# Two of a tile's eight spread chunks go from VectorE to ScalarE and GpSimd

## The chip, the cores and the metric

The kernel runs on one core of a Trainium2 chip. The metric is the device time of one execution in microseconds (us), as the median of several runs. One execution was also recorded by the hardware profiler, and all rows below come from it. PE is TensorE, DVE is VectorE, ACT is ScalarE, POOL is GpSimd.

## The reference

2304 tokens (64 images of 36 patches) of width 256 pass through a patch embedding, a gated scan with an MLP, and a layer of 4096 small experts of which each token uses 64 (8 heads, 8 each). The change is in the last part, cut to this:

```python
q = jnp.einsum('bnd,de->bne', x, w_q)              # then batch-normalised, split in 2 x 8 heads
sim = jnp.einsum('pbnhd,hkpd->pbnhk', q, keys)     # 2 x 8 x 64 key scores per token
sx, ix = top_k(sim[0], 8); sy, iy = top_k(sim[1], 8)
scores, pk = top_k(all pair sums of sx and sy, 8)  # 8 experts per head
indices = take_along_axis(ix * 64 + iy, pk)
h = gelu_new(einsum('bnd,bnhkd->bnhk', x, down_embed[indices]))
h = softmax(scores) * h
out = einsum('bnhk,bnhkd->bnd', h, up_embed[indices])
```

The kernel gathers nothing. It computes the gelu of every token with all 4096 experts, multiplies it by a dense matrix of weights that is zero except at a token's 64 experts, and multiplies the result with the whole up table.

## The kernel before

Until about 330 us the first part runs (two halves of three blocks of 384 tokens); the change does not touch it. Then come 18 tiles of 128 tokens, two to a block (r = 0 and r = 1), nine blocks. Blocks 1 to 6 run in a hardware loop with two blocks in its body. Every engine has its program written out by hand, and runs it strictly in order; semaphores couple them.

For one tile, with its lines:

- `sim` (L853, PE) scores the keys; `top_keys` and `top_pairs` (L1147 to L1189, DVE) choose the experts; `exps_step` (L488, L491, POOL) raises e to the scores; `weights` (L1208 to L1211, DVE) normalises them; `turn_picks` (L862, PE) transposes the choices and `copy_turned` (L586, ACT) copies them out of PSUM.
- `hots` (L1223 to L1243, DVE) builds one-hot matrices from them in SBUF. The first statement after the wait for `copy_turned` is L1223, the last is L1243, which lets PE begin to spread.
- `spread` (L877, L879, PE) multiplies one-hot by weighted one-hot. It gives the dense 128 x 4096 matrix of weights in eight chunks of 128 x 512, which alternate between PSUM banks 2 and 3. A chunk may only begin when the chunk two before it has been read out of the same bank. After every second chunk one matmul of an earlier `up` is put in.
- `products` (L1253, DVE) multiplies each chunk into the gelus `acts` in SBUF.
- `up` (L892, PE) multiplies `acts` with the up table; it begins when all eight products of the tile are done. `final` (L1259, DVE) adds the residual.
- `down` (L778, PE) and `gelus` (L602, ACT) make the gelus of the block that comes next.

`split_features` cuts the features of a later block into two f16 parts: ACT writes the first (L596), POOL the second (L496). Once, in block 0, `split_table` does the same to the second half of the down table in 16 steps that go back and forth between ACT (L622, L628) and POOL (L504); PE's `down` of block 2 waits for the last of them, and on POOL the `split_features` of block 2 and `exps_step(2)` are queued behind it.

The functions that the diff touches, with the profile's line numbers:

Of the kernel before, what the change touches and what calls it, by code (L numbers as in the profile page):

```python
# [6 lines left out]
ALU = mybir.AluOpType  # L7
ACT = mybir.ActivationFunctionType
# [6 lines left out]
P = 128  # L15
# [16 lines left out]
EA, EB = 128, 32  # L32
GB = 2
GT = GB * P
NBLK = TOKENS // GT
# [7 lines left out]
BQ = EB // 2  # L43
PAIRS = P // 2
PCH = PAIRS // 2
X_SCALE = 2.0 ** 11

W_SCALE = 2.0 ** 15
# [42 lines left out]
def vit_tower_kernel(nc, t):  # L91
    ctx = ExitStack()
    with ctx:
        def sem(name):
            return ctx.enter_context(nc.semaphore(name))
# [5 lines left out]
        ps = ctx.enter_context(nc.psum_tensor("ps", [P, 8, 512], F32))  # L101
# [14 lines left out]
        def carve(*shape, dt=F32):  # L116
            n = int(np.prod(shape)) // (2 if dt == F16 else 1)
            v = arena[:, at[0]:at[0] + n]
            at[0] += n
            assert at[0] <= ARENA, at[0]  # L120
            if dt != F32:
                v = v.bitcast(dt)
            if len(shape) == 2:
                v = v.rearrange("p (a b) -> p a b", a=shape[0])
            elif len(shape) == 3:
                v = v.rearrange("p (a b c) -> p a b c", a=shape[0], b=shape[1])
            elif len(shape) == 4:
                v = v.rearrange("p (a b c d) -> p a b c d", a=shape[0], b=shape[1], c=shape[2])
            return v
# [37 lines left out]
        up_w = carve(EB, DIM)  # L167
        feat_parts = [carve(2, DC * GT, dt=F16)]
        res_row = [carve(DIM)]
        assert at[0] <= acts_at  # L170
        at[0] = acts_at
        acts = carve(2, EB, GT)
# [135 lines left out]
        s_a = sem("acts_ready")  # L308
# [6 lines left out]
        s_vf = sem("turned_free")  # L315
        s_oh = sem("onehots_ready")
        s_g = sem("spread_ready")
        s_gf = sem("spread_free")
        s_o = sem("expert_out_ready")
        s_of = sem("expert_out_free")  # L320
        s_st = [sem("stored0"), sem("stored1")]
# [91 lines left out]
        def _(pool):  # L413
# [30 lines left out]
            with pool.Fori(0, HALVES) as hf:  # L444
# [16 lines left out]
                for kind, k in ROW_STEPS:  # L461
# [3 lines left out]
                    elif kind == "C":  # L465
# [3 lines left out]
                        a = resid[:, k]  # L469
# [16 lines left out]
            def exps_step(T):  # L486
                pool.wait_ge(s_ex, T + 1)
                pool.tensor_tensor(exps_in[:, :].rearrange("p (h k) -> p h k", h=HEADS), score[:, :, :],  # L488
                                   score[:, :, 0:1].to_broadcast([P, HEADS, TOPK]), ALU.subtract).then_inc(s_em, 1)
                pool.wait_ge(s_em, T + 1)  # L490
                pool.tensor_tensor(exps[:, :], row_exp[:, :], exps_in[:, :], ALU.pow).then_inc(s_e, 1)  # L491

            def split_features(i, par):

                pool.wait_ge(s_fhi, i)
                pool.tensor_tensor(feat_parts[par][:, 1, :], feat2[:, par].rearrange("p c n -> p (c n)"),  # L496
                                   feat_parts[par][:, 0, :], ALU.subtract).then_inc(s_fsplit, 1)
# [9 lines left out]
            split_features(1, 1)  # L507
            exps_step(0)
            exps_step(1)
            with pool.Fori(SPLIT_FIRST, BQ) as q:  # L510
                split_table(q)
            split_features(2, 0)
# [1 line left out]
            exps_step(3)  # L514
            with pool.Fori(1, NBLK - 2, 2) as i:
                for n in range(2):
                    split_features(i + n + 2, 1 - n)
                    exps_step(2 * (i + n) + 2)
                    exps_step(2 * (i + n) + 3)
            exps_step(TILES - 2)  # L520
            exps_step(TILES - 1)


        @block.scalar
        def _(act):
# [13 lines left out]
            with act.Fori(0, HALVES) as hf:  # L539
                for kind, k in STEPS:  # L540
                    if kind in ("tG", "tM"):

                        g, n = (0, COLS_USE[kind, k]) if kind == "tG" else (2, COLS_USE[kind, k])
# [6 lines left out]
                    elif kind == "G":  # L550

                        act.wait_ge(s_state, hf * BPH + k + 1)
                        for n in range(3 * DC):
                            g, e = n // DC, n % DC
# [26 lines left out]
            def copy_turned(T):  # L581

                act.wait_ge(s_v, T + 1)
                for m in range(2):
                    p0 = m * PAIRS
                    ins = nc.scalar.activation(  # L586
                        turned[p0:p0 + PAIRS, :, :, :],
                        ps[p0:p0 + PAIRS, 6, 0:3 * P].rearrange("p (c n) -> p c n", c=3)[:, :, p0:p0 + PAIRS]
                        .unsqueeze(3).to_broadcast([PAIRS, 3, PAIRS, 2]),
                        ACT.Copy)  # L590
                ins.then_inc(s_tv, 1)

            def split_features(i, par, loads):

                act.wait_ge(s_f2[par], loads)
                nc.scalar.activation(feat_parts[par][:, 0, :], feat2[:, par].rearrange("p c n -> p (c n)"),  # L596
                                     ACT.Copy).then_inc(s_fhi, 1)

            def gelus(i, par, first, end, scale):
                for q in range(first, end):  # L600
                    act.wait_ge(s_d, 16 * i + q + 1)
                    nc.scalar.activation(acts[:, par, 2 * q:2 * q + 2, :],  # L602
                                         ps[:, q % 2, :].rearrange("p (b n) -> p b n", b=2),
                                         ACT.Gelu_apprx_tanh, scale=scale).then_inc(s_a, 1)


            act.wait_ge(s_cen, HALVES * BPH)
            gelus(0, 0, 0, BQ, 1.0 / X_SCALE)

# [26 lines left out]
            gelus(1, 1, SPLIT_FIRST, TURN_FIRST, 1.0 / X_SCALE)  # L636
            copy_turned(0)
            gelus(1, 1, TURN_FIRST, BQ, 1.0 / X_SCALE)
            copy_turned(1)
            with act.Fori(SPLIT_FIRST, BQ) as q:  # L640
                split_table(q)
            split_features(2, 0, 32)
# [2 lines left out]
            gelus(2, 0, TURN_AT, AHEAD, back)  # L645

            def full_block(i, par, loads):
                copy_turned(2 * i + 1)
                if loads is not None:
                    split_features(i + 2, par, loads)  # L650
                gelus(i + 1, 1 - par, AHEAD, AHEAD + TURN_AT, back)
                copy_turned(2 * i + 2)
                gelus(i + 1, 1 - par, AHEAD + TURN_AT, BQ, back)
                if loads is not None:
                    gelus(i + 2, par, 0, AHEAD, back)

            with act.Fori(1, NBLK - 2, 2) as i:
                for n in range(2):
                    full_block(i + n, 1 - n, i * 8 + (24 if n == 0 else 40))
            full_block(NBLK - 2, 1, None)  # L660
            copy_turned(TILES - 1)


        @block.tensor
        def _(pe):
# [175 lines left out]

            pe.sem_inc(s_simf, 1)
            pe.sem_inc(s_vf, 1)
            pe.sem_inc(s_gf, 2)
            pe.sem_inc(s_of, 2)

            def sim(i, par, tiles):
# [18 lines left out]
            def spread(i, r, between=None):  # L866

                for ch in range(PAIRS // 8):  # L870
                    if ch == 0:
                        pe.wait_ge(s_oh, 2 * i + r + 1)
                    pe.wait_ge(s_gf, (2 * i + r) * 8 + ch + 1)
                    for p in range(8):
                        tt = ch * 8 + p
                        o = ps[:, 2 + ch % 2, p * 2 * EB:(p + 1) * 2 * EB]
                        nc.tensor.matmul(o, hot_a[:, tt, :], hot_b_hi[:, tt, :],  # L877
                                         start=True, stop=False)
                        ins = nc.tensor.matmul(o, hot_a[:, tt, :], hot_b_lo[:, tt, :],  # L879
                                               start=False, stop=True)  # L880
                    ins.then_inc(s_g, 1)
                    if between and ch % 2:
                        up(*between[:3], between[3] + ch // 2, between[3] + ch // 2 + 1)

            def up(i, par, r, first, end):
                if first == 0:

                    pe.wait_ge(s_gf, (2 * i + r) * 8 + 8 + 2)

                    pe.wait_ge(s_of, 2 * i + r + 2)  # L890
                for b in range(first, end):
                    ins = nc.tensor.matmul(ps[:, 7, r * DIM:(r + 1) * DIM], acts[:, par, b, r * P:(r + 1) * P],  # L892
                                           up_w[:, b, :], start=(b == 0), stop=(b == EB - 1))
                if end == EB:
                    ins.then_inc(s_o, 1)
# [63 lines left out]
        def _(dve):  # L959
# [15 lines left out]
            with dve.Fori(0, HALVES) as hf:  # L975
# [30 lines left out]
                for kind, k in ROW_STEPS:  # L1006
# [10 lines left out]
                    elif kind == "G":  # L1017

                        dve.wait_ge(s_outf, hf * OUT_USES + OUT_USE[kind, k] + 3 * DC + OB)
                        a, b, c = gates[:, 0], gates[:, 1], gates[:, 2]  # L1020
# [97 lines left out]
            with dve.Fori(0, SPLIT_FIRST) as q:  # L1118
                dve.wait_ge(s_d, q + 1)
                for n in range(2):  # L1120
                    b = q * 2 + n
# [123 lines left out]
            def products(i, par, r):  # L1245

                dve.wait_ge(s_a, 16 * i + 16 + 2)
                for ch in range(PAIRS // 8):
                    dve.wait_ge(s_g, (2 * i + r) * 8 + ch + 1)
                    a = acts[:, par, :, r * P:(r + 1) * P].rearrange("p b (m t) -> p m b t", m=2)[  # L1250
                        :, :, :, ch * 8:(ch + 1) * 8]
                    g = ps[:, 2 + ch % 2, :].rearrange("p (t m b) -> p m b t", m=2, b=EB)
                    V.tensor_tensor(a, a, g, ALU.mult).then_inc(s_gf, 1)  # L1253
# [18 lines left out]
            lk, n = linker(start_chain)  # L1272
# [37 lines left out]
            with dve.Fori(1, NBLK - 2, 2) as i:  # L1310
                lk, n = linker((i - 1) * (2 * per_tile) + pre)
# [3 lines left out]
            lk, n = linker(pre + (NBLK - 3) * 2 * per_tile)  # L1315
# [3 lines left out]
            lk, n = linker(pre)  # L1319
# [61 lines left out]
```

## Time and profile before

| what | us |
|---|---|
| median of 3 runs | 981.55 (979.26 to 981.9) |
| the profiled execution, its own time | 979.85 |
| its span, first to last instruction | 978.0 |
| PE, DVE, POOL, ACT busy in the span | 892.9, 723.4, 290.6, 210.6 |

A busy share says little here: PE and DVE hand work to each other several times per tile, so what matters is which of them the other waits for at each hand-over, and for how long.

### The profile page before, as it was taken

How to read it: one execution, taken by the hardware profiler on the slowest of the kernel's cores; microseconds unless marked ns; L12 is line 12 of the kernel's file. 1: busy time of each engine (PE TensorE's matmuls, PEld its weight loads, DVE VectorE, ACT ScalarE, POOL GpSimd, SP SyncE). 2: the span in 40 equal slices, each digit the busy share in tenths (PEclk: the TensorE clock that was granted, in tenths of full speed). 3: DMA queues.
4: the chain of work that ended last, by engine and by line, in shares of the span. 5: the costliest groups of instructions: out<-in, count | busy, mean ns of one | idle time of the engine just before them, and what ended most of it. 6: DMA issues, size and time to landing. Idle time of an engine off the chain costs nothing.

```text
span 978.0 us, 17652 instructions
## 1 busy us (share of the span) xinstructions
PE 892.9 (91%) x6518; PEld 717.4 (73%) x6518; DVE 723.4 (74%) x2379; ACT 210.6 (22%) x356; POOL 290.6 (30%) x115
## 2 busy tenths in 40 slices
PE   7989999899989976976999998998998999999788
PEld 5657788577778766755687786887887886886677
DVE  2763316534335698988999997998988998999982
ACT  0342312433212231330021040040040140220200
POOL 0123021122201046581171351350441531711700
PEclk9999999999999997997999999999999999999989
DMA  9800110000050400000000000000000000000000
GB/s 346 369 1 0 49 49 0 0 0 20 28 178 1 194 1 2 11 1 22 12 1 23 13 2 23 13 1 23 12 4 23 12 7 18 12 12 12 1 12 12
DMA packets 13954, 37.18 MB, mean 38 GB/s; under 512 B 1840, under 2 KB 10672, under 8 KB 12592
## 3 DMA queue, kind: packets, MB, share of 16 engines
q1 hardware_dynamic: 12864, 35.66, 9.8%
q8 instruction: 53, 0.87, 0.4%
q10 hardware_dynamic: 1008, 0.42, 0.2%
q14 instruction: 29, 0.24, 0.1%
HBM read 28.99 MB, written 7.08 MB: 37 GB/s over the span
## 4 chain that ended last, share of the span: by engine, by line
PE 63%; DVE 19%; issue 10%; POOL 4%; ACT 2%; DMA 0%; POOLq 0%; ACTq 0%; SPq 0%; DVEq 0%
PE ps L892 15%; PE ps L778 13%; PE ps L731 10%; PE ps L749 7%; PE ps L877 4%; PE ps L879 3%; DVE arena L1242 3%; PE ps L790 3%; DVE arena L1240 3%; DVE arena L1243 3%; PE ps L853 2%; DVE arena L1241 2%; POOL down_w L504 2%; PE ps L710 2%; PE ps L818 1%
## 5 line engine op out<-in xcount | busy, mean ns | idle before, releaser
L892 PE MATMUL ps<-arena 128*128 128x256 f32 x1152 | 272.4, 387 | 5.5 <-DVE arena L1259 4.7
L892 PEld LDWEIGHTS ps<-arena 128*128 128x128 f32 x1152 | 213.5, 192 | 33.8 <-DVE arena L1253 7.1
L491 POOL TENSOR_TENSOR exps<-row_exp,exps_in 128x64 f32<-128x64 f32 x18 | 189.8, 10547 | 1.4
L778 PE MATMUL ps<-arena,down_w 128*128 128x256 f16 x1440 | 163.0, 274 | 0.0
L778 PEld LDWEIGHTS ps<-arena,down_w 128*128 128x128 f16 x1440 | 141.8, 98 | 22.9 <-issue 5.1
L602 ACT ACTIVATE arena<-ps,act_scale 128x512 f32<-128x512 f32 x120 | 82.4, 687 | 331.1 <-PE ps L778 330.5
L877 PE MATMUL ps<-arena 128*128 128x64 f16 x1152 | 88.4, 201 | 51.4 <-DVE arena L1243 41.4
L877 PEld LDWEIGHTS ps<-arena 128*128 128x128 f16 x1152 | 79.5, 103 | 69.9 <-issue 36.1
L1253 DVE TENSOR_TENSOR arena<-arena,ps 128x512 f32<-128x512 f32 x144 | 93.3, 684 | 32.2 <-PE ps L879 31.4
L731 PE MATMUL ps<-arena 128*128 128x384 f32 x336 | 111.4, 487 | 4.4 <-ACT arena L556 4.4
L731 PEld LDWEIGHTS ps<-arena 128*128 128x128 f32 x336 | 62.6, 190 | 47.1 <-ACT arena L556 6.8
L879 PE MATMUL ps<-arena 128*128 128x64 f16 x1152 | 88.2, 200 | 0.0
L879 PEld LDWEIGHTS ps<-arena 128*128 128x128 f16 x1152 | 79.3, 103 | 2.6 <-issue 1.4
L1241 DVE TENSOR_TENSOR arena<-iota_row,turned 128x8192 f16<-128x8192 f16 x18 | 80.0, 4444 | 0.6
L442 POOL TENSOR_TENSOR rstd<-var_eps,neg_half 128x3 f32<-128x3 f32 x24 | 20.5, 853 | 185.3 <-DVE var_eps L995 185.1
L488 POOL TENSOR_TENSOR exps_in<-score 128x64 f32<-128x64 f32 x18 | 5.4, 302 | 220.3 <-DVE spare L965 220.3
L749 PE MATMUL ps<-arena 128*128 128x256 f32 x288 | 63.7, 381 | 1.5 <-ACT arena L579 1.1
L853 PE MATMUL ps<-w_sim,feat 128*128 128x512 f32 x144 | 64.9, 593 | 0.1
L496 POOL TENSOR_TENSOR arena<-feat,arena 128x512 f16<-128x512 f32 x8 | 19.0, 2380 | 152.7 <-ACT arena L596 152.7
L749 PEld LDWEIGHTS ps<-arena 128*128 128x128 f32 x288 | 54.2, 190 | 9.9 <-ACT arena L579 1.5
L1159 DVE FIND_INDEX8 top_i<-top_v,arena 128x8 uint16<-128x64 f32 x288 | 56.4, 218 | 0.0
L710 PE MATMUL ps<-arena 128*128 128x256 f32 x216 | 48.9, 388 | 4.4 <-DMA arena<-in_patches 4.4
(128 smaller groups left out, 1017.4 us busy)
## 6 DMA issues: line engine op xcount, KB each, us to landing
arena<-in_patches SPq DMA_DIRECT2D x4, 1152.0 KB, 13.6
down_w<-in_down SPq DMA_DIRECT2D x1, 4096.0 KB, 32.0
arena<-in_up SPq DMA_DIRECT2D x1, 4096.0 KB, 12.2
arena<-in_patches SPq DMA_DIRECT2D x6, 384.0 KB, 15.3
resid_dram<-arena SPq DMA_DIRECT2D x6, 384.0 KB, 2.6
feat_dram<-arena SPq DMA_DIRECT2D x6, 384.0 KB, 2.8
feat<-feat_dram SPq DMA_DIRECT2D x9, 256.0 KB, 3.1
arena<-resid_dram SPq DMA_DIRECT2D x18, 128.0 KB, 2.1
```

The costliest lines, as they stand in the source:

```text
L491: pool.tensor_tensor(exps[:, :], row_exp[:, :], exps_in[:, :], ALU.pow).then_inc(s_e, 1)
L602: nc.scalar.activation(acts[:, par, 2 * q:2 * q + 2, :], ps[:, q % 2, :].rearrange("p (b n) -> p b n", b=2), ACT.Gelu_apprx_tanh, scale=sc ...
L710: ins = nc.tensor.matmul(row_slot(j), patches[:, k, j, c, :], w_tok[:, c, :], start=(c == 0), stop=(c == KC - 1))
L731: ins = nc.tensor.matmul(out_slot(OUT_USE[kind, k] + n), w, cols[:, n_c % 2, c, :], start=(c == 0), stop=(c == DC - 1))
L749: ins = nc.tensor.matmul(row_slot(j), hidden[:, n, j * P:(j + 1) * P], w_mlp2[:, n, :], start=(n == 0), stop=(n == HC - 1))
L778: ins = nc.tensor.matmul(ps[:, q % 2, b * GT:(b + 1) * GT], down_parts[:, 2 * q + b, w, c * EA:(c + 1) * EA], feat_parts[par][:, x, c * GT ...
L853: ins = nc.tensor.matmul(ps[:, 4 + n, :], feat2[:, par, c, r * P:(r + 1) * P], w_sim[:, c, n * 512:(n + 1) * 512], start=(c == 0), stop=(c ...
L877: nc.tensor.matmul(o, hot_a[:, tt, :], hot_b_hi[:, tt, :], start=True, stop=False)
L879: ins = nc.tensor.matmul(o, hot_a[:, tt, :], hot_b_lo[:, tt, :], start=False, stop=True)
L892: ins = nc.tensor.matmul(ps[:, 7, r * DIM:(r + 1) * DIM], acts[:, par, b, r * P:(r + 1) * P], up_w[:, b, :], start=(b == 0), stop=(b == EB ...
L1241: V.tensor_tensor(pairwise(hot_a), places_row(iota_row, EA), of_pick(at_a, EA), ALU.is_equal)
L1253: V.tensor_tensor(a, a, g, ALU.mult).then_inc(s_gf, 1)
```

## The change

Chunks 1 and 4 of each tile (`SIDE`) are no longer multiplied on DVE. ACT copies such a chunk from its PSUM bank into a buffer of its own in SBUF (`copy_spread`), and POOL multiplies the buffer into `acts` (a new `products` on POOL). PE may reuse the bank when ACT's copy is done, and `up` waits for DVE's six and POOL's two products. The copies and products stand at fixed places in the programs of ACT and POOL.

```diff
+SIDE = (1, 4)
+MAIN = tuple(ch for ch in range(PAIRS // 8) if ch not in SIDE)
...
+        spread_copy = carve(2, 512)
...
 # POOL
+            def products(i, par, r):
+                pool.wait_ge(s_a, 16 * i + 16 + 2)
+                for n, ch in enumerate(SIDE):
+                    pool.wait_ge(s_gc, (2 * i + r) * 2 + n + 1)
+                    a = acts[:, par, :, r * P:(r + 1) * P].rearrange("p b (m t) -> p m b t", m=2)[
+                        :, :, :, ch * 8:(ch + 1) * 8]
+                    g = spread_copy[:, n, :].rearrange("p (t m b) -> p m b t", m=2, b=EB)
+                    pool.tensor_tensor(a, a, g, ALU.mult).then_inc(s_gp, 1)
...
             exps_step(0)
             exps_step(1)
+            products(0, 0, 0)
+            products(0, 0, 1)
             with pool.Fori(SPLIT_FIRST, BQ) as q:
                 split_table(q)
...
                 for n in range(2):
+                    products(i + n, 1 - n, 0)
+                    products(i + n, 1 - n, 1)
                     split_features(i + n + 2, 1 - n)
                     exps_step(2 * (i + n) + 2)
                     exps_step(2 * (i + n) + 3)
...
 # ACT
+            def copy_spread(i, r):
+                for n, ch in enumerate(SIDE):
+                    act.wait_ge(s_g, (2 * i + r) * 8 + ch + 1)
+                    act.wait_ge(s_gp, (2 * i + r) * 2 + n + 1)
+                    nc.scalar.activation(spread_copy[:, n, :], ps[:, 2 + ch % 2, :], ACT.Copy).then_inc(s_gc, 1)
...
             gelus(1, 1, TURN_FIRST, BQ, 1.0 / X_SCALE)
+            copy_spread(0, 0)
             copy_turned(1)
+            copy_spread(0, 1)
             with act.Fori(SPLIT_FIRST, BQ) as q:
                 split_table(q)
...
             def full_block(i, par, loads):
+                copy_spread(i, 0)
                 copy_turned(2 * i + 1)
+                copy_spread(i, 1)
                 if loads is not None:
                     split_features(i + 2, par, loads)
...
 # PE, spread
-                    pe.wait_ge(s_gf, (2 * i + r) * 8 + ch + 1)
+                    tile, used = 2 * i + r - (ch < 2), (ch - 2) % 8
+                    if used in SIDE:
+                        pe.wait_ge(s_gc, tile * 2 + SIDE.index(used) + 1)
+                    else:
+                        pe.wait_ge(s_gf, tile * len(MAIN) + MAIN.index(used) + 1 + len(MAIN))
...
 # PE, up
-                    pe.wait_ge(s_gf, (2 * i + r) * 8 + 8 + 2)
+                    pe.wait_ge(s_gf, (2 * i + r + 2) * len(MAIN))
+                    pe.wait_ge(s_gp, (2 * i + r + 2) * 2)
...
 # DVE, products
-                for ch in range(PAIRS // 8):
+                for ch in MAIN:
```

The line numbers of the changed kernel are higher than those of the kernel before, so the instructions are shown apart. First ACT in block 0, from the last gelus of block 1 to the table split; before it stands so:

```order
L602 ACTIVATE arena<-ps 128x512 [waits down_ready] x5
L586 ACTIVATE turned<-ps 64x384 [waits picks_turned]
L586 ACTIVATE turned<-ps 64x384
L640 UNCONDITIONAL_BRANCH
L640 ISA
L622 ACTIVATE down_w<-down_w,table_scale 128x512
```

In the changed kernel the same place on ACT reads (L632 is the gelu, L621 the new copy, L609 the copy of the turned choices, L652 the first step of the table split):

```order
L632 ACTIVATE arena<-ps 128x512 [waits down_ready] x5
L621 ACTIVATE arena<-ps 128x512 [waits side_spread_multiplied,spread_ready] x2
L609 ACTIVATE turned<-ps 64x384 [waits picks_turned]
L609 ACTIVATE turned<-ps 64x384
L621 ACTIVATE arena<-ps 128x512 [waits side_spread_multiplied,spread_ready] x2
L672 UNCONDITIONAL_BRANCH
L672 ISA
L652 ACTIVATE down_w<-down_w,table_scale 128x512
```

Between the copy of the second tile's choices and the table split now stand two copies that wait for the spread of that tile. POOL at the same place, before (L491 is the power in `exps_step`, L504 the table split, L496 the split of features):

```order
L488 TENSOR_TENSOR exps_in<-score 128x64 [waits scores_ready]
L491 TENSOR_TENSOR exps<-row_exp,exps_in 128x64 [waits exponents_ready]
L510 UNCONDITIONAL_BRANCH
L510 ISA
L504 ISA [waits table_first_parts_ready]
```

And POOL there in the changed kernel, where L506 is the new product:

```order
L493 TENSOR_TENSOR exps_in<-score 128x64 [waits scores_ready]
L496 TENSOR_TENSOR exps<-row_exp,exps_in 128x64 [waits exponents_ready]
L506 TENSOR_TENSOR arena<-arena 128x2x32x8 [waits side_spread_in_sbuf,acts_ready]
L506 TENSOR_TENSOR arena<-arena 128x2x32x8 [waits side_spread_in_sbuf]
L506 TENSOR_TENSOR arena<-arena 128x2x32x8 [waits side_spread_in_sbuf,acts_ready]
L506 TENSOR_TENSOR arena<-arena 128x2x32x8 [waits side_spread_in_sbuf]
L527 UNCONDITIONAL_BRANCH
L527 ISA
L519 ISA [waits table_first_parts_ready]
```

Four products of block 0 have come between `exps_step(1)` and the table split. Inside the loop, ACT before has this between the start of a block and its first gelu:

```order
L657 ISA
L586 ACTIVATE turned<-ps 64x384 [waits picks_turned]
L586 ACTIVATE turned<-ps 64x384
L595 ISA
L596 ACTIVATE arena<-feat 128x512 [waits features2_in1]
L601 ISA
L602 ACTIVATE arena<-ps,act_scale 128x512 [waits down_ready]
```

In the changed kernel it is this, with L626 for the split of features:

```order
L609 ACTIVATE turned<-ps 64x384 [waits picks_turned]
L609 ACTIVATE turned<-ps 64x384
L619 ISA
L620 ISA [waits spread_ready]
L621 ACTIVATE arena<-ps 128x512 [waits side_spread_multiplied]
L619 REGISTER_ALU
L620 REGISTER_ALU [waits spread_ready]
L621 ACTIVATE arena<-ps 128x512 [waits side_spread_multiplied]
L625 ISA
L626 ACTIVATE arena<-feat 128x512 [waits features2_in1]
L631 ISA
L632 ACTIVATE arena<-ps,act_scale 128x512 [waits down_ready]
```

The split of features, and POOL's half of it behind it, has moved from before the block's second spread to behind that spread's fifth chunk.

## Rows read from the trace of the kernel before

**Rows 1.** The page: engines' busy time, and the chain's shares by engine.

```profile
PE 892.9 (91%) x6518; PEld 717.4 (73%) x6518; DVE 723.4 (74%) x2379; ACT 210.6 (22%) x356; POOL 290.6 (30%) x115
...
PE 63%; DVE 19%; issue 10%; POOL 4%; ACT 2%; DMA 0%; POOLq 0%; ACTq 0%; SPq 0%; DVEq 0%
```

**Rows 2.** Waits, 450 to 930 us: total us, times, longest.

```profile
DVE arena L1253 <- PE ps L879: 24.6, 54, 3.0
...
PE ps L877 <- DVE arena L1243: 14.3, 7, 2.2
...
PEld ps L877 <- DVE arena L1253: 5.0, 24, 0.3
```

**Rows 3.** Timeline of DVE in block 4: start, us, instruction, idle before.

```profile
661.61 1.28 DVE L1253 TENSOR_TENSOR arena<-arena,ps 128x512 f32<-128x512 f32 x2 [0.27 <-PE ps L879]
...
665.48 0.59 DVE L1223 TENSOR_TENSOR wt_lo<-ps,turned 64x128 f16<-64x128 f32 x2 [0.81 <-ACT turned L586]
...
672.77 3.25 DVE L1242 TENSOR_TENSOR arena<-arena,turned 128x4096 f16<-128x4096 f16 x1
...
683.60 1.28 DVE L1253 TENSOR_TENSOR arena<-arena,ps 128x512 f32<-128x512 f32 x2 [0.17 <-PE ps L879]
```

**Rows 4.** Timeline of POOL in block 4.

```profile
671.60 2.27 POOL L496 TENSOR_TENSOR arena<-feat,arena 128x512 f16<-128x512 f32 x1 [19.89 <-ACT arena L596]
```

**Rows 5.** Timeline of PE in block 4.

```profile
664.82 0.45 PE L892 MATMUL ps<-arena 128*128 128x256 f32 x1 [0.39 <-DVE arena L1259]
...
678.47 0.20 PE L877 MATMUL ps<-arena 128*128 128x64 f16 x1 [2.21 <-DVE arena L1243]
```

**Rows 6.** Lines L1242 and L496: shortest, median, longest ns; first and last.

```profile
L1242 DVE TENSOR_TENSOR arena<-arena,turned x18: 2282/2284/3245, 363.9 to 949.7; 128x4096 f16<-128x4096 f16 x18
...
L496 POOL TENSOR_TENSOR arena<-feat,arena x8: 1152/2637/3044, 328.2 to 810.3; 128x512 f16<-128x512 f32 x8
```

**Rows 7.** Timeline of POOL around the table split of block 0.

```profile
370.14 10.54 POOL L491 TENSOR_TENSOR exps<-row_exp,exps_in 128x64 f32<-128x64 f32 x1
385.77 1.88 POOL L504 TENSOR_TENSOR down_w<-down_w  x1 [5.09 <-ACT down_w L628]
388.59 3.87 POOL L504 TENSOR_TENSOR down_w<-down_w  x1 [0.94 <-ACT down_w L628]
...
398.71 0.67 POOL L504 TENSOR_TENSOR down_w<-down_w  x1 [0.90 <-ACT down_w L628]
...
416.70 0.67 POOL L504 TENSOR_TENSOR down_w<-down_w  x1 [0.93 <-ACT down_w L628]
417.33 1.60 POOL L496 TENSOR_TENSOR arena<-feat,arena 128x512 f16<-128x512 f32 x1
```

**Rows 8.** Timeline of ACT just before the table split.

```profile
383.19 0.98 ACT L586 ACTIVATE turned<-ps 64x384 f16<-64x384 f32 x2 [18.33 <-PE ps L862]
```

**Rows 9.** Timeline of PE in blocks 0 and 1.

```profile
381.89 0.67 PE L892 MATMUL ps<-arena 128*128 128x256 f32 x2 [0.83 <-issue]
...
449.25 0.23 PE L877 MATMUL ps<-arena 128*128 128x64 f16 x1 [12.17 <-DVE arena L1243]
```

**Rows 10.** Timeline of DVE in block 0.

```profile
398.82 2.71 DVE L1253 TENSOR_TENSOR arena<-arena,ps 128x512 f32<-128x512 f32 x4 [1.54 <-PE ps L879]
401.82 1.29 DVE L1253 TENSOR_TENSOR arena<-arena,ps 128x512 f32<-128x512 f32 x2 [0.29 <-PE ps L879]
...
430.03 0.22 DVE L1208 TENSOR_REDUCE norm_z<-exps 128x8 f32<-128x64 f32 x1 [1.93 <-POOL exps L491]
```

**Rows 11.** Groups with shapes apart: count, busy us, mean ns, idle before.

```profile
L602 ACT ACTIVATE arena<-ps 128x512 f32<-128x512 f32 x24 | 14.2, 597 | 38.9 <-PE ps L790 38.9
...
L1253 DVE TENSOR_TENSOR arena<-arena,ps 128x512 f32<-128x512 f32 x144 | 93.3, 684 | 32.2 <-PE ps L879 31.4
```

**Rows 12.** Busy time by stretch, two spreads; PEclk is the granted clock.

```profile
657.90:664.00 6.10, 6.10 (x139) 5.33 (x138) 5.39 (x12) 0.69 (x1) 0.00 (x0) 1.00 0.01 3
...
817.70:821.30 3.60, 3.56 (x54) 3.20 (x55) 1.38 (x2) 0.00 (x0) 0.00 (x0) 0.54 0.02 5
```

More of the change, by code:

```diff
@@ L317, in vit_tower_kernel @@
         s_g = sem("spread_ready")
-        s_gf = sem("spread_free")
+        s_gf = sem("main_spread_multiplied")
+        s_gc = sem("side_spread_in_sbuf")
+        s_gp = sem("side_spread_multiplied")
         s_o = sem("expert_out_ready")
@@ L519, in _ @@
                     exps_step(2 * (i + n) + 3)
+            products(NBLK - 2, 1, 0)
+            products(NBLK - 2, 1, 1)
             exps_step(TILES - 2)
             exps_step(TILES - 1)
+            products(NBLK - 1, 0, 0)
+            products(NBLK - 1, 0, 1)
         @block.scalar
@@ L660, in _ @@
             full_block(NBLK - 2, 1, None)
+            copy_spread(NBLK - 1, 0)
             copy_turned(TILES - 1)
+            copy_spread(NBLK - 1, 1)
         @block.tensor
@@ L843, in _ @@
             pe.sem_inc(s_vf, 1)
-            pe.sem_inc(s_gf, 2)
+            pe.sem_inc(s_gf, len(MAIN))
+            pe.sem_inc(s_gp, 2)
             pe.sem_inc(s_of, 2)
```

## The prediction

> **What bounds the kernel now.** I read the page first, for who is busy, then the chain, then the waits of the looped blocks, then two places in the timeline: one block of the loop, and block 0.
>
> By busy share DVE (74%) looks like a second bottleneck beside PE (91%), and POOL and ACT look free; the chain that ended last is 63% PE and 19% DVE [rows 1]. The change takes 36 products of 0.684 us off DVE, 24.6 us in all [rows 11]. Whether that is worth anything is decided at the hand-overs. In the looped blocks DVE waits for PE at the products 54 times, 24.6 us in all; PE waits for DVE's products 24 times, 5.0 us in all and never over 0.3 [rows 2]. So PE sets the pace of a spread and DVE follows: in block 4 its products of chunks 4 and 5 begin after a wait of 0.27 us for PE in the first spread, those of chunks 6 and 7 after one of 0.17 us in the second [rows 3]. Freeing DVE there mostly lengthens its waiting. What PE does wait for in each block is the one-hots of the second tile, L1243: 14.3 us over 7 times, up to 2.2 [rows 2, 5]. Those one-hots cannot start earlier because DVE is freer, since DVE already waits 0.81 us for ACT's copy of the choices, which waits for PE [rows 3].
>
> But they can become shorter. L1242 takes 2.28 us normally and 3.25 us at the longest [rows 6]. In block 4 a long one begins at 672.77, inside POOL's L496 (671.60, for 2.27 us) [rows 3, 4], and L496 itself ranges from 1.15 to 3.04 us [rows 6]. The two hold each other up. The Trainium skill says so too (SBUF — State Buffer, section Who interferes with whom): a DVE instruction with two SBUF inputs and a GpSimd instruction that reads SBUF exclude each other. The trace agrees, with 3.25 against 2.28 us.
>
> **Part 1: the loop.**
>
> (a) *The stretched one-hot goes.* ACT's L596 now stands behind the copies of the second tile's chunks, so POOL's L496 runs after that spread, not during the one-hots before it. There DVE runs products and the addition of the key bias, each with one input in PSUM. Such products did not disturb POOL: the table-split step at 398.71 took 0.67 us beside a run of them that began at 398.82 [rows 7, 10]. Saved: 3.25 - 2.28 = 0.97 us, on the path, since PE waits 2.21 us there [rows 5]. It happens in blocks 1 to 6, where a later block's features are split: -5.8 us. The delay of L496 itself costs nothing: `down` needs its result only at the end of the block, behind the whole `up` of the second tile.
>
> (b) *The spread waits less.* Chunks 3 and 6 now wait for an ACT copy of 0.60 us, by the gelu with the same shape and source [rows 11], which starts when the chunk two before them ends, and not for a product of 0.684 that can queue behind another; chunk 7 waits for the product of chunk 5, which no longer queues behind that of chunk 4. PE's waits for L1253 are 5.0 us over the 14 spreads of this window [rows 2]; I take half to be recovered, about 0.18 us a spread, 17 spreads: -3.0 us. Bounds: 0 and -5.0 (all of them).
>
> (c) *POOL's products before `up`.* In block 4 the first spread begins at about 657.9 and `up` of that tile at 664.82, 6.9 us later [rows 5, 12]. DVE takes chunk 4 at 661.61 after waiting for it [rows 3], so it is ready 3.7 us in and copied at 4.4. A POOL product of this shape is not in the trace. Below it is bounded by L496's 1.15 us, above by its 3.04 us, both with 512 elements a partition [rows 6]. I take 1.6 us, the L496 at 417.33 [rows 7]: near the lower end because DVE's neighbours don't disturb it, but not at it because this product steps through both inputs. Then it ends 6.0 us in, 0.9 before `up` starts. At 3.04 the two POOL products in a row end 8 us in, 1 us late, and PE has the 2.21 - 0.97 us of waiting left to swallow it. So nothing, at either bound.
>
> The Trainium skill has a rule here (GPSIMD Engine Reference, section Performance pitfalls for Q7 kernels): a GpSimd read whose step is over 8 bytes costs about 2.9 cycles an element and not 1.9. The copied chunk is read in steps of 64 f32. By that rule, 1.15 us would become an estimated 1.76 us, and the sum below would rise by 0.3 us.
>
> (d) *Clock.* In the first spread of block 4 PE ran at the full 2.4 GHz (139 matmuls in 6.10 us), in the second of block 6 mostly at 1.2 (54 in 3.56 us) [rows 12]. 54 at the first pace are 2.4 us, so such a stretch costs 1.2 us. That one followed a wait like the one of 2.21 us, which (a) shortens. I count half of it: -0.6 us.
>
> Sum of the loop: -9.4 us.
>
> **Part 2: block 0, once.** Here the cost lies.
>
> (e) *The first tile's `up`.* It waits for POOL's two products now. POOL is in the power of `exps_step(1)` until 370.14 + 10.54 = 380.68 [rows 7], and the products are queued behind it. With 1.6 us each they end at 383.9, and `up`, which began at 381.89 [rows 9], begins 2.1 us later. Bounds 1.2 and 5.0 us. The second tile's transposed choices, and all PE work up to the second spread, are queued behind this `up`, so that spread moves by 2.1 us too. PE is idle about 3 us on the way; a half-clock stretch after it costs 1.2 us, and I count half, +0.6.
>
> (f) *The table split.* On ACT it began when the second tile's choices were copied, at 383.19 + 0.98 = 384.17, and POOL's first step at 385.77, 1.6 us later [rows 7, 8]. Now ACT first waits for chunk 4 of the second spread. DVE took that chunk at 401.82, after a wait for PE [rows 10], so it was ready then; with (e) it is ready at 404.5, copied at 405.1, and POOL's first step is at 406.7, where POOL's own product of that chunk also ends.
>
> The split took until 416.70 + 0.67 = 417.37, 31.6 us, but its start was slow: steps of 1.88 and 3.87 us beside the one-hots, against 0.67 later [rows 7]. From 398.71 to 416.70 there are 11 steps, 1.64 us each; the sixteen at that pace are 15 x 1.64 + 0.67 = 25.2 us. The new window meets more of DVE's two-input instructions on small tiles, for which I add 0.8 (bounds 0 and 3, one step like the slow ones). End: 406.7 + 26.0 = 432.7, which is 15.3 us later than 417.37.
>
> (g) *Who waits for it.* On POOL, L496 and `exps_step(2)` are queued behind the split: both start 15.3 us later, L496 at about 432.7 instead of 417.33 [rows 7]. DVE's `weights(2)` waited for exactly this power, 1.93 us until 430.03 [rows 10]; everything behind it on DVE, the choices of tile 3 and the one-hots of tile 2, moves along, and PE, idle for 12.17 us before the first spread of block 1 at 449.25 [rows 9], can make none of it good. So the delay reaches the path almost whole: +15.0 us (L496 0.3 to 0.4 shorter with DVE at rest).
>
> Bounds of block 0: +12 (products of 1.15 us, no disturbance, full clock) and +21 (products of 3.04, 3 us of disturbance, half clock).
>
> **The sum.** +15.0 - 9.4 = +5.6 us on the profiled execution's 979.85: 985.5 us, 0.6% slower. That execution lies 1.7 us below the median of the three runs and 0.6 above the lowest. I leave the forecast on its scale, which puts it 4 us above the median. A difference under 0.3%, about 3 us, cannot be told from no change.
>
> **Rivals.**
>
> 1. *A wash.* The same mechanism at its mild end: +12 in block 0 and all of PE's waits for products recovered, -5.8 - 5.0 - 1.2 = -12. That is about 980, no change. Against it: the stretch of idle POOL before the split is given by the program's order, not by durations; only (e) and the 0.8 can shrink. 16 in 100.
>
> 2. *Faster: DVE's relief reaches the path.* If the last product of a spread ends one product earlier, relative to PE, than now, the choices and one-hots behind it move by 0.68 us a tile: 16 tiles, -11 us more, about 975. It decides when DVE is still behind PE at chunk 7. For it: the one-hots of the next block are ready only just as PE comes for them. Against it: before chunks 6 and 7 DVE waited for PE [rows 3]; it is not behind. 9 in 100.
>
> 3. *Much slower: POOL's product is long.* Over about 3.5 us the two products of a tile outlast the slack in (c), and each further microsecond of a product puts up to 2 us on 8 first tiles and 2 on block 0. At 4.5 us that is about +15 more, some 1000. For it: no row has this access pattern. Against: DVE's own product with the same steps takes 0.684 us, as much as its others of that size [rows 11]. 10 in 100.
>
> 4. My forecast: block 0 loses more than the loop gains. 65 in 100, with a range of its own from 982 to 991.
>
> **Numbers.** 985.5 is the likeliest case. The range 980.5 to 994 takes in the mild end and block 0 at +21 with a loop of only -6.5; it leaves out rival 2 and most of rival 3. Slower by over 0.3%: 65 and rival 3's 10, less a few at the mild end of my forecast, 0.72. Same: 0.18. Faster: 0.10.
>
> **What would show it.** Right: POOL's first table step near 406, its last near 432; `weights(2)` near 445; no L1242 over 2.4 us in blocks 1 to 6, PE's wait before the second spread near 1.2 us; block length down by 1 to 1.5 us; DVE's waits for PE at the products longer. Wrong: a table split that ends before 428; POOL products over 3 us; `up` that waits for POOL in the loop; a block that shrinks by more than 2 us.

## The result, and the profile after

The changed kernel takes 986.29 us (median of 12 runs, 982.89 to 988.32), the kernel before 981.0 (12 runs, 979.26 to 983.84). The ratio is 1.0046, 95% interval 1.0029 to 1.0063: half a per cent slower.

The page of the changed kernel, engines and chain, against [rows 1]:

```profile
PE 897.4 (91%) x6518; PEld 720.2 (73%) x6518; DVE 696.1 (71%) x2343; ACT 231.3 (23%) x392; POOL 328.9 (33%) x151
...
PE 64%; DVE 18%; issue 11%; POOL 3%; ACT 2%; DMA 0%; POOLq 0%; ACTq 0%; SPq 0%; DVEq 0%
```

DVE lost 27.3 us of work and the span grew from 978.0 to 986.4 us. (The profiled execution of the changed kernel took 988.21 us, near the longest of its twelve runs, and that of the kernel before 979.85, near its shortest; so the spans differ by more than the medians.) The waits of the looped blocks (466 to 946 us; total, times, longest), against [rows 2], say where DVE's free time went:

```profile
DVE arena L1295 <- PE ps L920: 43.8, 56, 3.0
...
PEld ps L918 <- DVE arena L1295: 4.9, 24, 0.3
```

DVE waits for PE at the products 43.8 us, not 24.6: most of the work taken from it became waiting. The second row is PEld, the loading of weights, which overlaps the matmuls; its waits for the products did not shrink (4.9 us, 5.0 before). The spread itself did become shorter. The last matmul of the second spread of block 4, before and after, in a program whose first one began at 678.47 [rows 5] and at 690.72 (below):

```profile
683.94 0.19 PE L879 MATMUL ps<-arena 128*128 128x64 f16 x1
...
696.08 0.19 PE L920 MATMUL ps<-arena 128*128 128x64 f16 x1
```

From the first start to the last end that is 5.66 us before and 5.55 after.

The profiled execution of the changed kernel runs 1.6 us late before any changed instruction: `exps_step(1)` starts on POOL at 371.76, not 370.14 [rows 7]. In the comparisons of times of block 0 below, and of starts in block 1, this 1.62 us is taken off. POOL's timeline in block 0 (L506 is the new product, L519 the table split, L511 the split of features):

```profile
371.76 10.54 POOL L496 TENSOR_TENSOR exps<-row_exp,exps_in 128x64 f32<-128x64 f32 x1
382.27 2.94 POOL L506 TENSOR_TENSOR arena<-arena 128x512 f32<-128x512 f32 x2
404.91 1.54 POOL L506 TENSOR_TENSOR arena<-arena 128x512 f32<-128x512 f32 x1 [19.69 <-ACT arena L621]
407.32 1.56 POOL L506 TENSOR_TENSOR arena<-arena 128x512 f32<-128x512 f32 x1 [0.87 <-ACT arena L621]
408.83 0.68 POOL L519 TENSOR_TENSOR down_w<-down_w  x1
...
432.64 0.67 POOL L519 TENSOR_TENSOR down_w<-down_w  x1 [0.93 <-ACT down_w L658]
433.27 1.17 POOL L511 TENSOR_TENSOR arena<-feat,arena 128x512 f16<-128x512 f32 x1
...
434.77 10.54 POOL L496 TENSOR_TENSOR exps<-row_exp,exps_in 128x64 f32<-128x64 f32 x1
```

From 385.2 to 404.9 us POOL waits for ACT's copy of a chunk; before, it had started on the table at 385.77. The first step is 21.4 us later, the end of the split (433.31) 14.3 us later. Who waits for it, on DVE (`weights` of tile 2), then on PE (the first tile's `up`; the first spread of block 1), against [rows 9, 10]:

```profile
445.35 0.22 DVE L1250 TENSOR_REDUCE norm_z<-exps 128x8 f32<-128x64 f32 x1 [11.92 <-POOL exps L496]
```

```profile
385.48 0.76 PE L934 MATMUL ps<-arena 128*128 128x256 f32 x1 [2.95 <-POOL arena L506]
...
464.57 0.23 PE L918 MATMUL ps<-arena 128*128 128x64 f16 x1 [12.16 <-DVE arena L1285]
```

DVE's wait for POOL's power grew from 1.93 to 11.92 us, and block 1 starts 13.7 us late.

One more cost shows on PE. After the 2.95 us of waiting for POOL, the first `up` began at half the clock (1.2 GHz) and went over to the full one (2.4 GHz) before 389 us (stretch, its length; PE, PEld, DVE, ACT and POOL busy with instructions in brackets; granted clock; DMA share and GB/s):

```profile
385.50:388.50 3.00, 3.00 (x9) 2.44 (x10) 0.14 (x1) 0.97 (x2) 0.00 (x0) 0.50 0.00 0
389.00:392.00 3.00, 3.00 (x15) 2.64 (x15) 2.97 (x2) 0.00 (x0) 0.00 (x0) 1.00 0.00 0
```

Nine matmuls in the first stretch, fifteen in the second. So the second spread of block 0 began 3.3 us late (its first matmul at 403.04 - 1.62 against 398.08), though `up` had begun 2.0 us late.

In the loop it is the other way round. Two lines with their shortest, median and longest duration (ns), against [rows 6], and PE in block 4, against [rows 5]:

```profile
L1284 DVE TENSOR_TENSOR arena<-arena,turned x18: 2281/2284/2285, 365.6 to 958.1; 128x4096 f16<-128x4096 f16 x18
...
L511 POOL TENSOR_TENSOR arena<-feat,arena x8: 1151/1160/1187, 329.8 to 833.9; 128x512 f16<-128x512 f32 x8
```

```profile
678.13 8.01 PE L934 MATMUL ps<-arena 128*128 128x256 f32 x36 [0.50 <-DVE arena L1301]
...
690.72 0.20 PE L918 MATMUL ps<-arena 128*128 128x64 f16 x1 [1.15 <-DVE arena L1285]
```

No step of the one-hots is stretched any more (3245 before, 2285 ns now), POOL's split takes 1.15 to 1.19 us everywhere (up to 3.04 before), and PE waits 1.15 us for the second one-hots of the block, not 2.21. `up` (678.13) does not wait for POOL. The new instructions, with shapes apart (count, busy us, mean ns):

```profile
L506 POOL TENSOR_TENSOR arena<-arena 128x512 f32<-128x512 f32 x36 | 55.6, 1547 | 235.7 <-ACT arena L621 235.7
...
L621 ACT ACTIVATE arena<-ps 128x512 f32<-128x512 f32 x36 | 21.5, 597 | 205.0 <-PE ps L920 205.0
```

The whole bill can be read from the first matmul of each spread. From the first spread of a block to the second, and from there to the next block, in us (starts of L877 before, L918 after):

```
block          1      2      3      4      5      6      7
1st to 2nd
  before   21.90  20.54  22.02  20.54  22.05  20.54  19.58
  after    22.23  19.48  20.97  19.48  21.04  19.48  19.45
2nd to next
  before   47.16  49.90  47.16  49.52  47.16  48.60  47.14
  after    47.16  49.66  47.17  49.69  47.16  47.08  47.13
```

In blocks 2 to 6 the first half of a block is 1.01 to 1.06 us shorter. With 1.5 us from the second half of block 6 the program has 6.9 us back by its end. Block 6 is 2.6 us shorter in all, over the 2 us that the prediction had listed as a sign of being wrong; the 1.5 us are a stretch at half the clock that is gone (see (d) below). Block 0 had cost 13.7.

### The profile page after: what moved, and what is told of

Its sections match the earlier page's. It is cut to its first block, busy times and chain, and to the rows that moved or that the text cites. A ratio compares the mean times of both kernels' runs of the same rounds, so it can differ in the third digit from the quotient of the medians.

```text
span 986.4 us, 17774 instructions
## 1 busy us (share of the span) xinstructions
PE 897.4 (91%) x6518; PEld 720.2 (73%) x6518; DVE 696.1 (71%) x2343; ACT 231.3 (23%) x392; POOL 328.9 (33%) x151
## 4 chain that ended last, share of the span: by engine, by line
PE 64%; DVE 18%; issue 11%; POOL 3%; ACT 2%; DMA 0%; POOLq 0%; ACTq 0%; SPq 0%; DVEq 0%
PE ps L934 16%; PE ps L814 13%; PE ps L767 10%; PE ps L785 6%; PE ps L918 4%; PE ps L920 3%; PE ps L826 3%; PE ps L890 3%; DVE arena L1282 3%; DVE arena L1285 3%; DVE arena L1284 3%; DVE arena L1283 2%; PE ps L746 2%; PE ps L854 1%; DVE top_i L1201 1%
## 5 line engine op out<-in xcount | busy, mean ns | idle before, releaser
L496 POOL TENSOR_TENSOR exps<-row_exp,exps_in 128x64 f32<-128x64 f32 x18 | 189.8, 10546 | 1.4
L814 PE MATMUL ps<-arena,down_w 128*128 128x256 f16 x1440 | 165.6, 277 | 8.8 <-POOL arena L511 8.8
L632 ACT ACTIVATE arena<-ps,act_scale 128x512 f32<-128x512 f32 x120 | 82.4, 687 | 240.4 <-PE ps L814 239.8
L506 POOL TENSOR_TENSOR arena<-arena 128x512 f32<-128x512 f32 x36 | 55.6, 1547 | 235.7 <-ACT arena L621 235.7
L918 PE MATMUL ps<-arena 128*128 128x64 f16 x1152 | 86.4, 200 | 45.2 <-DVE arena L1285 35.1
L918 PEld LDWEIGHTS ps<-arena 128*128 128x128 f16 x1152 | 78.6, 103 | 62.9 <-issue 30.8
L1295 DVE TENSOR_TENSOR arena<-arena,ps 128x512 f32<-128x512 f32 x108 | 71.2, 685 | 55.5 <-PE ps L920 55.3
L767 PEld LDWEIGHTS ps<-arena 128*128 128x128 f32 x336 | 62.6, 190 | 47.1 <-ACT arena L579 6.8
L920 PE MATMUL ps<-arena 128*128 128x64 f16 x1152 | 86.1, 200 | 0.0
L621 ACT ACTIVATE arena<-ps 128x512 f32<-128x512 f32 x36 | 21.5, 597 | 205.0 <-PE ps L920 205.0
```

What stands on the lines that cost most here:

```text
L632: nc.scalar.activation(acts[:, par, 2 * q:2 * q + 2, :], ps[:, q % 2, :].rearrange("p (b n) -> p b n", b=2), ACT.Gelu_apprx_tanh, scale=sc ...
L767: ins = nc.tensor.matmul(out_slot(OUT_USE[kind, k] + n), w, cols[:, n_c % 2, c, :], start=(c == 0), stop=(c == DC - 1))
L814: ins = nc.tensor.matmul(ps[:, q % 2, b * GT:(b + 1) * GT], down_parts[:, 2 * q + b, w, c * EA:(c + 1) * EA], feat_parts[par][:, x, c * GT ...
L918: nc.tensor.matmul(o, hot_a[:, tt, :], hot_b_hi[:, tt, :], start=True, stop=False)
```

## The experiments

Times are medians beside runs of the kernel before on the same chip; the kernels e1 to e4 shared one set of these, e5 to e7 another, and e8 and e9 had one each.

**e1: block 0 stays on DVE.** The edit lets each tile choose:

```diff
+SIDE0, SIDE1, SIDEL = 0, 0, 1        # tile 0, tile 1, all others
+def on_side(i, r):
+    return (SIDE0, SIDE1)[r] if isinstance(i, int) and i == 0 else SIDEL
...
-                for ch in MAIN:
+                for ch in MAIN if on_side(i, r) else range(PAIRS // 8):
```

with the copies, POOL's products and the waits left out where a tile is not on the side path.

> The changed kernel, but both tiles of block 0 have all eight products on DVE; the other 16 tiles are as changed. My theory (the loss is the table split, which waits in block 0 for the second spread; the loop gains): the split ends near 417 us again, block 1's first spread begins near 449, the loop keeps its gain of 7 us, time 973 to 975.5 against 981. Rival (the loss is in the loop: copies and products on ACT and POOL hold PE up): 981 or more.

970.42 us against 980.8, ratio 0.9892 (0.9871 to 0.9913). PE at the second spread of block 3 and the first of block 4:

```profile
607.63 0.20 PE L936 MATMUL ps<-arena 128*128 128x64 f16 x1 [1.15 <-DVE arena L1303]
...
654.79 0.20 PE L936 MATMUL ps<-arena 128*128 128x64 f16 x1
```

And its first spread of block 1, 1.4 us late from the start, against 449.25 before [rows 9] and 464.57 in the changed kernel:

```profile
450.61 0.23 PE L936 MATMUL ps<-arena 128*128 128x64 f16 x1 [12.18 <-DVE arena L1303]
```

The whole loss sits in block 0; without it the change is a gain, 2.6 us more than the best that I expected (see the last section on the clock).

**e2: block 0 alone on the side path** (`SIDE0, SIDE1, SIDEL = 1, 1, 0`).

> The opposite half: chunks 1 and 4 go over ACT and POOL in the two tiles of block 0 alone, and all other tiles are as before. My theory: the split ends 14 us later and nothing is given back, 993 to 997. Rival (block 0 costs little): 981 to 984.

996.52 us (one run). POOL's first and last step of the split:

```profile
407.95 0.68 POOL L533 TENSOR_TENSOR down_w<-down_w  x1
...
431.80 0.67 POOL L533 TENSOR_TENSOR down_w<-down_w  x1 [0.93 <-ACT down_w L674]
```

The same two times as in the changed kernel, once the late starts are taken off (0.8 us here, 1.6 there), and nothing that pays for them. e1 and e2 are the two halves: -10 and +16 us, together about the +5 of the whole change.

**e3: only the order on POOL.** No copy, no product, one line moved in the kernel before:

```diff
                 for n in range(2):
-                    split_features(i + n + 2, 1 - n)
                     exps_step(2 * (i + n) + 2)
+                    split_features(i + n + 2, 1 - n)
                     exps_step(2 * (i + n) + 3)
```

> The kernel before, with one edit: POOL's split of the later block's features (L496) stands behind the first exps_step of its block instead of ahead of it; no copy and no product is moved. My theory (the loop's gain is mostly that L496 no longer runs inside the one-hots): no L1242 over 2.4 us in blocks 1 to 6, 5.8 us gained, 974.5 to 976.5. Rival (the gain is DVE's relief from two products a tile): 981, no change.

972.31 us against 980.8, ratio 0.9911 (0.9889 to 0.9933). The same two lines as above:

```profile
L1242 DVE TENSOR_TENSOR arena<-arena,turned x18: 2282/2284/2752, 365.4 to 941.3; 128x4096 f16<-128x4096 f16 x18
...
L496 POOL TENSOR_TENSOR arena<-feat,arena x8: 1152/1158/1603, 329.7 to 837.3; 128x512 f16<-128x512 f32 x8
```

The one-hots stretched by the features' split are gone (the 2752 ns are in block 0, beside the table split). This one line has most of e1's gain, 8.5 of 10.4 us, without moving any work off DVE. It is 2 us more than I expected, as in e1.

**e4: the side path without the move.** e1 with the split of features ahead of the second tile again:

```diff
                 copy_turned(2 * i + 1)
-                copy_spread(i, 1)
                 if loads is not None:
                     split_features(i + 2, par, loads)
+                copy_spread(i, 1)
 # POOL
-                    products(i + n, 1 - n, 1)
                     split_features(i + n + 2, 1 - n)
+                    products(i + n, 1 - n, 1)
```

> As e1_block0_dve, but ACT's and POOL's split of features stand ahead of the second tile's copies and products again, as they did before the change. My theory: L1242 is back at 3.25 us in blocks 1 to 6 and only the shorter waits in the spreads are left, 1 to 2 us gained, 979 to 980. Rival (DVE's relief is the gain): 974 to 976, like e1_block0_dve.

980.36 us against 980.8, ratio 0.9999 (0.9985 to 1.0013): no change. The one-hots and PE's wait are those of before:

```profile
L1302 DVE TENSOR_TENSOR arena<-arena,turned x18: 2282/2284/3246, 362.6 to 948.3; 128x4096 f16<-128x4096 f16 x18
```

```profile
609.51 0.20 PE L936 MATMUL ps<-arena 128*128 128x64 f16 x1 [2.12 <-DVE arena L1303]
```

So 32 products taken off DVE, some 22 us of its work, are worth nothing that can be measured; even the 1 to 2 us that I expected cannot be seen. They were taken from the spreads, where DVE waits for PE.

**e5: chunks 1 and 6.** e1 with `SIDE = (1, 6)`.

> As e1_block0_dve, but chunks 1 and 6 go over ACT and POOL, not 1 and 4, so that DVE has one product to do after the last chunks of a spread, not two in a row. From the start of a block's second spread to the next block's first took 47.16 us in the kernel before, the changed one and e1 alike, though that spread became 0.11 us shorter. My theory (DVE's last two products in a row, which no edit so far shortened, set that stretch together with PE): it falls by about 0.1 us, until PE's own work sets it, 0.7 us in all, 969.5 to 970.5. Rival (PE alone sets it): 47.16 us, as e1, or some tenths more where up waits for POOL's later product.

970.47 us against 981.32, ratio 0.9896 (0.9875 to 0.9918); in time it cannot be told from e1. In the trace it can (PE, same places as in e1):

```profile
605.10 0.20 PE L936 MATMUL ps<-arena 128*128 128x64 f16 x1 [0.59 <-DVE arena L1303]
...
652.14 0.20 PE L936 MATMUL ps<-arena 128*128 128x64 f16 x1
```

652.14 - 605.10 = 47.04 us, where e1 has 654.79 - 607.63 = 47.16. DVE shows where the difference comes from: its last products of that spread, and its last one-hots of the next block, first in e1, then in e5:

```profile
612.75 1.29 DVE L1313 TENSOR_TENSOR arena<-arena,ps 128x512 f32<-128x512 f32 x2 [0.29 <-PE ps L938]
...
652.35 2.29 DVE L1303 TENSOR_TENSOR arena<-arena,wt_lo 128x4096 f16<-128x4096 f16 x1
```

```profile
610.69 0.69 DVE L1313 TENSOR_TENSOR arena<-arena,ps 128x512 f32<-128x512 f32 x1 [0.73 <-PE ps L938]
...
649.70 2.29 DVE L1303 TENSOR_TENSOR arena<-arena,wt_lo 128x4096 f16<-128x4096 f16 x1
```

Counted from the first matmul of the spread, the last product ends 6.41 us in with e1 and 6.28 with e5. From there DVE works without a pause over 0.04 us until the one-hots are done, and in both kernels PE's next spread begins 0.15 us after that. So my theory holds: DVE's last two products in a row had kept PE's 0.11 us from counting. How far PE itself would let the stretch fall is not shown; in e5 its own work ends within about 0.01 us of DVE's, as the last matmuls before the spread then begin at nearly their usual distance (0.120 us against 0.109; 0.237 in e1).

**e6 and e7: one tile of block 0 each** (`SIDE0, SIDE1, SIDEL = 1, 0, 0` and `0, 1, 0`).

> The kernel before, with chunks 1 and 4 of the very first tile alone over ACT and POOL. My theory (its products are queued behind the first power on POOL, and up behind them; the table split starts only that much later): the first up begins 2 us later, the split ends 2 to 3.5 us later, 982.5 to 985. Rival (all of block 0's loss comes from this queue): 990 or more.

> The kernel before, with chunks 1 and 4 of the second tile alone over ACT and POOL. My theory (the table split waits on ACT for the fifth chunk of this tile's spread, and on POOL for its product): POOL's first step of the split is at 404 to 405 and the last ends near 430, 11 to 13 us later than before, 991 to 995. Rival (first tile's queue is the cause): 981 to 984.

e6 takes 982.98 us against 981.32, ratio 1.0024 (1.0008 to 1.0041); e7 takes 990.18 (one run, a microsecond under the range). POOL's first table step in e6, then first and last in e7 (0.9 and 1.0 us late from the start, against 385.77 and 416.70 before):

```profile
389.23 1.87 POOL L533 TENSOR_TENSOR down_w<-down_w  x1 [4.72 <-ACT down_w L674]
```

```profile
404.80 0.67 POOL L533 TENSOR_TENSOR down_w<-down_w  x1
...
428.61 0.67 POOL L533 TENSOR_TENSOR down_w<-down_w  x1 [0.93 <-ACT down_w L674]
```

The second tile's chunk 4 holds the split (18 us at its first step); the first tile's queue on POOL only shifts it (2.5 us). Whether ACT's copies or POOL's products ahead of the split would do so alone was not tried: in the changed kernel ACT's first two table steps end at 408.39 and POOL's product of chunk 4 at 408.88.

**e8 and e9: the loop's jump back.** In all traces so far PE starts blocks 3 and 5, the ones behind the end of the loop's body, 2.2 to 2.9 us late, waiting for nothing that the profile shows. e8 writes out PE's program for blocks 1 to 6 on top of e5; e9 does the same for DVE, ACT and POOL too.

```diff
-            with pe.Fori(1, NBLK - 2, 2) as i:
-                for n in range(2):
-                    full_block(i + n, 1 - n, True)
+            for i in range(1, NBLK - 2):
+                full_block(i, i % 2, True)
```

> As e5_side_1_6, with PE's program for blocks 1 to 6 written out and no loop on PE (the other engines keep theirs). In the kernels so far the two blocks behind the end of PE's loop body begin 2.5 us late, and their first spread often runs partly at 1.2 GHz, 1.4 us longer. Theory: the gap is PE's jump back, and the slow stretch follows the gap; without the jump the two periods of 49.8 us become 47.0, no first spread of blocks 3 and 5 takes over 5.7 us, 4 to 8 us gained against e5, 962.5 to 966.5. Rival (DVE's or ACT's own jump back holds the spread up as long, or PE's longer program arrives late): 970 or more.

972.8 us against 980.8, ratio 0.9916 (0.9899 to 0.9934): the rival. PE starts at once and waits two chunks later, and DVE shows why:

```profile
587.66 0.20 PE L936 MATMUL ps<-arena 128*128 128x64 f16 x1 [2.85 <-DVE arena L1312]
```

```profile
586.92 0.69 DVE L1312 TENSOR_TENSOR arena<-arena,ps 128x512 f32<-128x512 f32 x1 [3.09 <-issue]
```

> As e8_pe_unrolled, with the programs of DVE, ACT and POOL for blocks 1 to 6 written out too (SP keeps its loop). In e8 PE began blocks 3 and 5 without a gap, made two chunks, and then waited 2.85 us for DVE's first product. Theory (that was DVE's own jump back): no wait over 1 us at these two places, their periods fall from 49.8 to 47.0 us, 5 to 8 us gained against e5, 962.5 to 966. Rival (the programs written out arrive late, or the wait has another cause): 969 or more.

965.22 us against 981.58, ratio 0.9856 (0.9827 to 0.9885), the fastest version: 5 us under e5 and 16 under the kernel before. All periods from a second spread to the next block are now 47.0 to 47.1 us, blocks 3 and 5 too. Which of DVE, ACT and POOL had to lose its jump was not tried one by one; e8's row shows it for DVE.

## Why the prediction was right

It named the place of the loss, the place of the gain and the sign, and the sizes mostly.

- *(e), right.* The first `up` was to start 2.1 us late and started 2.0 late (385.48 - 1.62 = 383.86 against 381.89). POOL's product was to take 1.6 us and takes 1.547. The Trainium skill's rule on steps over 8 bytes (GPSIMD Engine Reference, Performance pitfalls for Q7 kernels) gave an estimate of 1.76; the measured 1.55 against 1.16 for the split, another instruction of the same size, is a smaller surcharge than that rule's. The stretch at half the clock behind the wait, of which (e) counted half, came whole: the second spread is 3.3 us late and not 2.7.
- *(f) and (g), right, (f) 1.0 us too dear and (g) 1.3 with it.* Forecast for the first table step 406.7, for the end 432.7, for the delay 15.0; measured 407.2, 431.7 and 13.7. The first step came 0.5 us later than forecast, as (e)'s spread came 0.6 later. The 0.8 us of disturbance did not come, and the steps followed each other at 1.59 us and not 1.64: the sixteen took 24.5 us, not 26.0.
- *(a), right.* 0.97 us a block in blocks 1 to 6; the table above shows about 0.95 of it, and e3 and e4 isolate it.
- *(b), three times too large.* A full-clock spread fell from 5.66 to 5.55 us, 0.11 and not 0.18, and only the first spread of a block passes it on: about 0.9 us and not 3.0. Two steps failed. The price was taken from a row of PEld, the weight loads, read as PE's own waits; these waits are as long after the change (4.9 against 5.0 us), so they could not price the term. And every spread was taken to be on the path. After the second spread of a block DVE's chain, which begins behind its last two products, is as long as PE's, and these did not move: 47.16 us before, after and in e1 (e5).
- *(c), right:* no wait of `up` for POOL in the loop.
- *(d), the clock, open in size.* The stretch in block 6 went, worth 1.5 us; another came, in the first spread of block 1, which took 8.30 us instead of 7.01, at a mean clock of 0.63 in the 9 us shown:

```profile
464.00:473.00 9.00, 8.43 (x135) 7.50 (x136) 4.42 (x10) 1.19 (x2) 2.77 (x2) 0.63 0.01 2
486.80:492.40 5.60, 5.60 (x135) 5.00 (x136) 3.14 (x5) 1.71 (x3) 2.83 (x2) 1.00 0.01 3
```

(Columns as above; the second row is the next spread, at 2.4 GHz.) So from block 1 on the program gave 6.9 us back and not 9.4.

The sum was +5.6 us; the traces give 13.7 - 6.9 = +6.8, the medians +5.3. Two errors of about 2.5 us in the loop and 1.3 us in block 0 partly cancel. That 5.6 lies so near 5.3 is therefore partly luck: the twelve runs of the changed kernel alone spread over 5.4 us, and each trace is of one run. Rival 2, that DVE's relief reaches the path, is refuted by e4 for chunks 1 and 4; e5, which does end the last product earlier, finds 0.12 us a block.

## What to carry to other kernels

Work taken off a busy engine is worth nothing where that engine then waits for another; look at who ends the wait, at the very place that the work is taken from, before moving any. A moved instruction takes with it everything queued behind it in order, so look at the one-off phases as closely as at the loop: here moving two products a tile bought nothing measurable in 16 tiles and cost 14 us in the other two. And when such a change does gain, test whether an order that it moved by the way is the gain; one moved line (e3) had most of it.

## What the runs showed of the hardware

- POOL and DVE hold each other up in SBUF: 0.96 us on a DVE instruction of 2.28 us, and up to 1.9 us on a POOL instruction of 1.15; e3 removes both from the loop by the order alone. Beside DVE's products, with one input in PSUM, POOL's products took 1.48 to 1.58 us, all much alike. The Trainium skill says the same (SBUF — State Buffer, Who interferes with whom): a DVE instruction with two SBUF inputs contends with a GpSimd instruction that reads SBUF, one with at most one SBUF input and outside the 2-port modes does not.
- A hardware loop's jump back cost 2.2 to 2.9 us on PE and 3.1 on DVE in e8; the two overlap. The Trainium skill has a mechanism for it (Runtime: NRT & Kernel Launch, Instruction fetch mechanics: a taken branch whose target lies outside the two pages of instructions at hand forces a fetch of it before execution goes on); the runs show the time and that it goes when the loops are written out, not the fetch.
- The granted clock moves the time of one and the same program: the changed kernel's shortest run (982.89) had a mean of 0.976, its longest (988.32) 0.967. e1 gained 10.4 us where (a) and the measured (b) make 6.7, and e3 8.5 where (a) makes 5.8; in their profiles three spreads that took 7.1 us before take 5.6 to 6.1, which is 4.4 us in e1 and 3.9 in e3. The wait ahead of such a spread does not decide it by its length: behind 2.59 us the first spread of block 3 took 7.14 us in the kernel before, behind 2.73 us 5.61 in e1. Whether the shorter waits keep the clock up or the pattern of waits happens to fall well is open: the changed kernel has the short waits and two of the slow spreads.
